# Routed experts: the up product in half-precision high and low parts, with scales found on the chip

## What was changed

The up product of an expert is no longer made in float32. Weights and tokens are scaled by a power of two, rounded to float16 (`high`), and what the rounding left is kept as a second float16 (`low`); three products (high by high, low by high, high by low) replace each float32 product, as `MEET` lists them. The power of two of each expert is found on the chip: ScalarE squares the expert's up weights with a running sum, TensorE adds the sums of the 128 partitions, VectorE makes a power of two from the exponent's bits. The inverse scale goes into the silu and into the multiplication behind it. The first two experts' sums and that of the tokens are made during `routing`; those of expert e+2 during expert e, and the high and low parts of expert e+1 during expert e. Column blocks go in pairs (three of 320 results in place of six of 160), linear and gate half each in a bank of its own. All results are turned on TensorE. In `routing`, 4 squares over tokens and 6 over weights are added on ScalarE, two small matmuls on TensorE behind the last block's up product, and a chain of ten small operations on VectorE at its end.

The core of the diff (the routing part and declarations cut):

```diff
+def half_exponent(nc, bits, to, at, n):
+    top = BIAS + TOP + (BIAS - 1) // 2 - 0.5
+    return nc.vector.tensor_scalar(bits[:, to:to + n], bits[:, at:at + n], -0.5, float((top + 1) * (1 << MANTISSA)), ALU.mult, ALU.add)
...
 # TensorE
+                def sum_squares(e):
+                    pe.wait_ge(s_sq, FIRST_SQ + (e - AHEAD + 1) * PAIRS)
+                    pe.wait_ge(s_x, e * 3)
+                    nc.tensor.matmul(square_sums, ones[:], marks[:, MARK_SQ + e * PAIRS:MARK_SQ + (e + 1) * PAIRS],
+                                     start=True, stop=True).then_inc(s_ss, 1)
+
+                def up(e, i):
+                    n = e * PAIRS + i
+                    pe.wait_ge(s_wlo, FIRST_WEIGHTS + n + 1)
+                    for s_, to, free in ((1, gate_bank(n), (s_silu, FIRST_SILU + n - 1)), (0, lin_bank(n), (s_mid, n - 1))):
+                        if n > 1:
+                            pe.wait_ge(*free)
+                        for f in range(2):
+                            for k in range(KD):
+                                for w, x in MEET:
+                                    last = nc.tensor.matmul(to[:, f * CAP:(f + 1) * CAP], w1[w][e % 2][:, i, k, s_, f * P:(f + 1) * P],
+                                                            xe[x][e % 2][:, k], start=(k == 0 and w == 0 and x == 0),
+                                                            stop=(k == KD - 1 and x == 1))
+                        last.then_inc(s_pre, 1)
...
+                    up(e, 0)
+                    up(e, 1)
+                    if e + 1 < NE:
+                        turn_in(e + 1)
...
+                    up(e, 2)
+                    if e:
+                        turn_out(e - 1)
...
+                    down(e, range(0, 4))
+                    if e + AHEAD < NE:
+                        sum_squares(e + AHEAD)
+                    down(e, range(4, KF)).then_inc(s_y, 1)
 # ScalarE
+                def weights_high(e, i):
+                    act.wait_ge(s_w[e % RING], (e // RING + 1) * 16)
+                    act.wait_ge(s_sc, scale_steps(e, 3))
+                    wait(act, s_pre, ((e - 2) * PAIRS + i + 1) * 2)
+                    nc.scalar.activation(w1[0][e % 2][:, i], up_piece(ring[e % RING], i), ACT.Copy,
+                                         scale=marks[:, MARK_S + e:MARK_S + e + 1]).then_inc(s_whi, 1)
+
+                def weights_squared(e, i):
+                    act.wait_ge(s_w[e % RING], (e // RING + 1) * 16)
+                    act.wait_ge(s_sq, FIRST_SQ + (e - AHEAD) * PAIRS + i)
+                    at = MARK_SQ + e * PAIRS + i
+                    nc.scalar.activation(squares[:], up_piece(ring[e % RING], i), ACT.Square, accum_out=marks[:, at:at + 1]).then_inc(s_sq, 1)
...
+                    silu(e, 0)
+                    if ahead:
+                        weights_high(e + 1, 0)
+                    if after:
+                        weights_squared(e + AHEAD, 0)
+                    silu(e, 1)
+                    if ahead:
+                        tokens_high(e + 1)
...
+                        weights_high(e + 1, 1)
+                    if after:
+                        weights_squared(e + AHEAD, 1)
+                    silu(e, 2)
...
+                    if after:
+                        weights_squared(e + AHEAD, 2)
+                    if ahead:
+                        weights_high(e + 1, 2)
                     act.wait_ge(s_y, e + 1)
 # VectorE
+                def weights_low(e, i):
+                    dve.wait_ge(s_whi, FIRST_WEIGHTS + e * PAIRS + i + 1)
+                    nc.vector.scalar_tensor_tensor(out=w1[1][e % 2][:, i], in0=up_piece(ring[e % RING], i), scalar=marks[:, MARK_S + e:MARK_S + e + 1],
+                                                   in1=w1[0][e % 2][:, i], op0=ALU.mult, op1=ALU.subtract).then_inc(s_wlo, 1)
...
+                    gated(e, 0)
+                    if ahead:
+                        turn_late(e + 1)
+                        weights_low(e + 1, 0)
+                    gated(e, 1)
+                    if ahead:
+                        tokens_low(e + 1)
+                        weights_low(e + 1, 1)
+                    gated(e, 2)
+                    if e:
                         weigh(e - 1)
+                    if after:
+                        scale_total(e + AHEAD)
+                        scale_half(e + AHEAD)
+                    if ahead:
+                        weights_low(e + 1, 2)
+                    if after:
+                        scale_power(e + AHEAD)
+                        scale_inverse(e + AHEAD)
```

More of the change, by code:

```diff
@@ L47, with up_piece, power_only, inverse_of @@
 MEET = ((0, 0), (1, 0), (0, 1))
+UP = KD * 2 * FFN
+PAIRS = KF // 2
+EXP_BITS, BIAS, MANTISSA = 0x7f800000, 127, 23
+TOP = 14
+LEAST = 1e-18
+MARK_S, MARK_INV, MARK_SQ = 0, NE, 2 * NE
+MARK_XSQ = MARK_SQ + NE * PAIRS
+MARK_X, MARK_XINV = MARK_XSQ + B, MARK_XSQ + B + 1
+def up_piece(v, i):
+    return v[:, 0:UP].rearrange("p (k s c f) -> p c k s f", k=KD, s=2, c=PAIRS)[:, i]
+def half_exponent(nc, bits, to, at, n):
+    top = BIAS + TOP + (BIAS - 1) // 2 - 0.5
+    return nc.vector.tensor_scalar(bits[:, to:to + n], bits[:, at:at + n], -0.5, float((top + 1) * (1 << MANTISSA)), ALU.mult, ALU.add)
+def power_only(nc, bits, to, at, n):
+    return nc.vector.tensor_scalar(bits[:, to:to + n], bits[:, at:at + n], EXP_BITS, None, ALU.bitwise_and)
+def inverse_of(nc, marks, bits, to, at, n):
+    return nc.vector.tensor_scalar(bits[:, to:to + n], bits[:, at:at + n], -1.0, marks[:, MARK_XINV:MARK_XINV + 1], ALU.mult, ALU.add)
 def keep_busy(nc, to, ones_bf, rows, n):
@@ L203, in gather @@
                     in_offset=bass.IndirectOffsetOnAxis(ap=idx[u][c][:, 0:1], axis=0)).then_inc(s_got[u], 16)
-        base_sems = routing(nc, sem, A, bank, xT, hist, ident, ones, ones_bf, idle_rows, slot_row, (turn, sw1, sw2), s_wg, s_sw, load_experts, gather,
-                tok, ctx_rows, out, s_base)
+        base_sems, up_sems, scale_sems = routing(nc, sem, A, bank, xT, hist, ident, ones, ones_bf, idle_rows, slot_row, (turn, sw1, sw2), s_wg, s_sw, load_experts, gather,
+                tok, ctx_rows, out, s_base, ring, s_ew)
         ring += [sb(f"ring{u}", [P, WROW]) for u in range(AHEAD, RING)]
-        experts(nc, sem, A, bank, ident, ring, s_ew, got, last_rows, s_got, gather, name_rows, out, s_base, xT, hist, base_sems)
+        experts(nc, sem, A, bank, ident, ones, turn[:].rearrange("p k c -> p (k c)"), ring, s_ew, got, last_rows, s_got, gather, name_rows, out, s_base, xT, hist, base_sems, up_sems, scale_sems)
 def gru(nc, sem, A, bank, xT, hist, ident, ones, ones_bf, condT, slot_row, s_x, s_const, load_ffn_up, load_ffn_down, load_next,
@@ L1456, in _, with routing @@
                 dve.wait_ge(s_add, KD + B * TOP0 * KD)
-def routing(nc, sem, A, bank, xT, hist, ident, ones, ones_bf, idle_rows, slot_row, weights, s_wg, s_w, load_next, gather, tok, ctx_rows, out, s_out):
+def routing(nc, sem, A, bank, xT, hist, ident, ones, ones_bf, idle_rows, slot_row, weights, s_wg, s_w, load_next, gather, tok, ctx_rows, out, s_out, ring, s_ew):
     with ExitStack() as own:
@@ L1469, in routing @@
         turn, sw1, sw2 = weights
+        marks = turn[:].rearrange("p k c -> p (k c)")
+        bits = marks.bitcast(U32)
         vrev = t("vrev", [P, TH])
@@ L1500, in routing @@
         s_sum = sem("base_summed")
+        s_sq, s_ss, s_sc = sem("rows_and_weights_squared"), sem("squares_summed"), sem("scale_chain_of_weights")
         up = [(bank[0], bank[1]), (bank[2], bank[3])]
@@ L1597, in _ @@
                             nc.tensor.transpose(bank[7][0:CAP - P, 0:P], order[:, 1, P:CAP], ident[:]).then_inc(s_ot, 1)
+                    if b == B - 1:
+                        pe.wait_ge(s_tok, len(CAPS))
+                        pe.wait_ge(s_sq, B + AHEAD * PAIRS)
+                        nc.tensor.matmul(bank[6][:, 0:B], ones[:], marks[:, MARK_XSQ:MARK_XSQ + B], start=True, stop=True)
+                        nc.tensor.matmul(bank[7][:, 0:AHEAD * PAIRS], ones[:], marks[:, MARK_SQ:MARK_SQ + AHEAD * PAIRS],
+                                         start=True, stop=True).then_inc(s_ss, 1)
                     for d in range(KD):
@@ L1653, in _ @@
                             high_weights(f + 3)
+                        if b == 0 and f < B:
+                            if f:
+                                act.wait_ge(s_sq, f)
+                            nc.scalar.activation(orow[:, 0].rearrange("p (k j) d -> p k (j d)", k=KD), hist[:, :, f], ACT.Square,
+                                                 accum_out=marks[:, MARK_XSQ + f:MARK_XSQ + f + 1]).then_inc(s_sq, 1)
+                        if 1 <= b <= AHEAD and f < PAIRS:
+                            act.wait_ge(s_dense, GROUPS)
+                            act.wait_ge(s_ew[b - 1], 16)
+                            n_sq = (b - 1) * PAIRS + f
+                            if n_sq:
+                                act.wait_ge(s_sq, B + n_sq)
```

(189 more changed lines are left out.)

5 lines of the change are left out of this document (2 added, 3 removed).

## The computation

```python
NUM_EXPERTS = 64; FFN = 768; CAPACITY = 160          # H = 256
shared_out = _swiglu(x, shared_w1, shared_w2)
gates = softmax(x @ wg.T); w_topk, idx_topk = top_k(gates, 8)
# buf[e, rank] = x[token], the first 160 tokens of each expert
h = jnp.einsum('ech,efh->ecf', buf, expert_w1)       # 160x256 by 256x1536: the up product
x1, x2 = jnp.split(h, 2, axis=-1)
out = jnp.einsum('ecf,ehf->ech', x1 * jax.nn.silu(x2), expert_w2)   # the down product
# each row of out, times its gate, is added to its token's row of shared_out
```

## Where the time went without the edit

| what | value |
|---|---|
| time, median of 3 (range) | 2120.77 us (2119.76 to 2120.81) |
| span of the profiled execution | 2122.2 us (the timed executions stand in the row above) |
| TensorE matmul busy, whole span | 2086.9 us, 98% |
| VectorE, ScalarE, GpSimd busy, whole span | 74%, 48%, 20% |
| the experts, 1600 to 1800 us: matmul, VectorE, ScalarE busy | 200.00, 156.41, 52.29 us of 200 |
| the same stretch: granted TensorE clock, DMA share, GB/s | 1.00 (2.4 GHz), 0.83, 274 |

### Its profile

How to read it: one execution, slowest core, us unless ns; L and a number is a source line. 1 busy time by engine, 2 the same in 40 slices (tenths; PEclk the granted TensorE clock), 3 DMA queues, 4 the chain that set the end, 5 groups by cost and what they waited for, 6 DMA issues and landing times. The chain is left out here.

```text
span 2122.2 us, 80906 instructions
## 1 busy us (share of the span) xinstructions
PE 2086.9 (98%) x32737; PEld 1965.7 (93%) x32746; DVE 1567.4 (74%) x9004; ACT 1025.7 (48%) x3981; POOL 415.2 (20%) x560
## 2 busy tenths in 40 slices
PE   8999999999999999999999999999999999999997
PEld 7899999999999999999778888767999999999997
DVE  7887778787887787888745655592777777777775
ACT  4665565665665665655546767432222222222221
POOL 0000000000000000000000000444555555555553
PEclk6555555555555555555699999999999999999999
DMA  3001000000000000000003221404788888888882
GB/s 128 4 4 44 4 4 4 4 4 4 4 4 4 4 4 4 4 4 4 3 1 128 80 100 60 157 21 181 264 277 280 264 275 284 267 271 281 273 264 59
DMA packets 55543, 213.59 MB, mean 101 GB/s; under 512 B 11579, under 2 KB 40961, under 8 KB 46977
## 3 DMA queue, kind: packets, MB, share of 16 engines
q1 hardware_dynamic: 36276, 184.41, 23.6%
q0 software_dynamic: 17408, 23.61, 5.9%
q10 hardware_dynamic: 1484, 0.40, 0.1%
HBM read 192.82 MB, written 15.57 MB: 98 GB/s over the span
## 5 line engine op out<-in xcount | busy, mean ns | idle before, releaser
L1902 PE MATMUL bank<-xe,ring 128*128 128x160 f32 x3072 | 439.8, 300 | 0.7 <-DVE xe L1960 0.7
L1902 PEld LDWEIGHTS bank<-xe,ring 128*128 128x128 f32 x3072 | 423.9, 190 | 0.9 <-issue 0.9
L1953 DVE STREAM_TRANSPOSE turned<-ye 32x64 f32<-32x64 f32 x1240 | 291.0, 235 | 16.1
L871 PEld LDWEIGHTS bank<-keep_part,Us 128*128 128x128 f16 x6120 | 273.4, 111 | 0.4 <-issue 0.4
L1666 POOL MEMSET cum<- 128x320 f32 x1 | 0.4, 364 | 1333.5 <-POOLq L1056 1333.5
L1938 ACT ACTIVATE gate_f<-bank 128x160 f32<-128x160 f32 x384 | 116.4, 303 | 287.9 <-PE bank L1902 282.6
L871 PE MATMUL bank<-keep_part,Us 128*128 128x4 f16 x6120 | 255.5, 169 | 0.0
L1843 POOL DMA_INDIRECT out_rows<-res,to_row x128 | 192.3, 1502 | 251.3 <-issue 231.0
L871 PE MATMUL bank<-raw,Us 128*128 128x4 f16 x6132 | 240.3, 167 | 1.0 <-issue 1.0
L514 ACT ACTIVATE r_h<-bank 128x8 f32<-128x8 f32 x512 | 92.7, 181 | 276.1 <-PE bank L871 275.6
L1913 PE MATMUL bank<-mid,ring 128*128 128x160 f32 x1536 | 221.3, 301 | 2.7 <-issue 2.7
(11 more groups left out here) (281 smaller groups left out, 4048.9 us busy)
## 6 DMA issues: line engine op xcount, KB each, us to landing
ring<-in_ew SPq DMA_DIRECT2D x64, 2304.0 KB
raw<-in_L_cond_ew SPq DMA_DIRECT2D x16, 1024.0 KB, 7.0
ctx_rows<-rows SPq DMA_DIRECT2D x2, 1280.0 KB, 6.7
dense_w<-in_L_ffn_W SPq DMA_DIRECT2D x2, 1024.0 KB, 9.4
dense_w<-in_L_cond_sw SPq DMA_DIRECT2D x2, 1024.0 KB, 6.3
out_rows<-res,to_row POOLq DMA_INDIRECT x128
xT<-in_xT SPq DMA_DIRECT2D x2, 864.0 KB, 10.7
dense_w<-in_sw1T SPq DMA_DIRECT2D x1, 1536.0 KB, 9.9
```

The lines of the kernel that those rows point to most:

```text
L871: last = nc.tensor.matmul(pre[g][q][:, jj, m, :], Us[:, g, p, k, m * P:(m + 1) * P], x[part][:, k * B:(k + 1) * B], start=False, stop=Fals ...
L1902: last = nc.tensor.matmul(bank[f % UPS][:, s_ * CAP:(s_ + 1) * CAP], w1[u][:, k, s_ * FFN + f * P:s_ * FFN + (f + 1) * P], xe[e % 2][:, k] ...
L1953: last = nc.vector.transpose(y[:, :, q, :], ye[e % 2][q * SQ:(q + 1) * SQ, :, j * SQ:(j + 1) * SQ])
```

## Timing with the edit

New time over old: 0.985, so faster.

The kernel after takes 2089.02 us (median, 2087.55 to 2090.22) beside 2120.79 us before: a ratio of 0.985, with a 95% interval of 0.9838 to 0.9862. It is 31.8 us faster; the forecast was 10.

A forecast was written before the change was run, and what follows sets the result against it. TensorE was taken as the bound at 10.00 us an expert; a 9.75 us chain through ScalarE gives 15 us back over 62 experts, less about 5 for the first: 10 us faster, 2110 us, range 2070 to 2148.

The forecast's parts named there:

- the up product: On TensorE, 72 half-precision passes at an estimated 0.072 us replace 48 passes, falling from 6.5 to 5.2 us an expert.
- TensorE's own work: TensorE's work per expert without waits, with four transposes and the sum of squares added: falls to about 9.3 us.
- VectorE's load: VectorE's work per expert, estimated to stay near 8.3 us.
- which chain closes last: Inside the down product, TensorE waits for ScalarE's three squares for expert e+2; this chain sets 9.75 us an expert.
- the length of that chain: From expert start through ScalarE's squares to the down product's end: 9.75 us, 0.25 under the kernel before.
- ScalarE's part: Three silus, two high parts, three squares with reads and the token copy on ScalarE: 7.3 us less small overlaps.
- the first gate half: Opening of the chain, from the start of an expert: about 1.05 us.
- the sum: TensorE's sum of squares of expert e+2, inside the down product after all three squares: 0.3 us.
- the rest of the down product: On TensorE behind the sum of squares, where four float32 products remain: 1.1 us.
- the first expert's price: First expert splits weights before its product, and its ScalarE waits for the third expert's weights: costs about 5 us.
- The rival with a faster ScalarE: If ScalarE is quicker than its rows, TensorE's own work sets the pace: near 2075 us; no separate chance given.

## Review

### Why the prediction was right in its direction and too small

**The main cause.** The kernel is 31.8 us faster because 72 half-precision passes of 160 columns (0.069 us each, 4.98 us an expert) replace 48 float32 passes (0.136 us, 6.53) on TensorE, which was the bound with 10.00 us an expert. With only those passes put back to float32, on stand-in tokens and with all else of the change kept, the kernel took 2165.17 us: 76 us more. The rest of the change is a cost, 45 us over the kernel before: the four transposes of results and the sum of squares on TensorE, 0.66 us an expert. Of these 45 us, 40 are the 61 experts. The passes give 1.55 us an expert, the rest takes 0.66, and 0.33 goes into a wait: 10.00 becomes 9.45.

**Right: the up product and TensorE's own work.** The forecast had 5.2 us for the half-precision passes and 9.3 us for TensorE's own work; they are 4.98 and 9.12 (the latter from the run without the third square, where TensorE had no gap). VectorE's load, forecast as 8.3 us an expert, is 8.2 (174.11 us of 200, at 9.45 an expert).

**Right: which chain closes last.** The forecast said that TensorE would wait inside the down product for the third of ScalarE's three squares of the up weights, since the sum of squares stands between its 16th and 17th pass. Three quarters of the result transposes taken away, 0.33 us of TensorE's time ahead of that sum, left the time at 2087.86 us; leaving out the third square, work of another engine, gave 2067.32. With both out the time was 2057.62, so the transposes do count once ScalarE does not hold the sum.

**Wrong: the length of that chain, the term that was mis-sized.** The forecast put the whole chain at 9.75 us an expert; it is 9.41 in the expert that the trace was read for (from 1696 us) and 9.45 in the mean. The step that failed is ScalarE's part, between the first gate half and TensorE's sum: 7.3 us by the forecast, 6.96 by the trace (1696.19 to 1703.15). The other terms came out near: the first gate half 1.04 us (1.05), the sum 0.24 (0.3), the rest of the down product 1.17 (1.1). The forecast added durations, of three silus, two high parts, three squares with their reads and the token copy, and took off only 0.1 for overlaps. In the trace after, start to start, these steps take 6.80 us (1696.19 to 1702.99): a silu 0.41 to 0.43, not 0.44; a high part 1.04; a square with its read 1.04, not 1.2. Each record contains about 0.1 us in which the next instruction already runs: a square of 1.04 us is followed by its read after 0.95, the read of 0.19 by the next operation after 0.09. So the read of the accumulator adds little. A silu's record is longer than was assumed (0.51 to 0.53 us, not 0.44), and still the next operation starts 0.41 to 0.43 us after it. The Trainium skill, page "ScalarE: Activation LUTs", section "What ACT_TABLE_LOAD costs", states that an operand read per partition adds about 93 ns and that back-to-back operations overlap by about 93 ns. This trace agrees, with means of 1144 ns for a high part (scale from memory) and 1052 for a square, and both at a pace of 1.04 us. The 0.30 us between 9.75 and the mean of 9.45, times 61 experts, are 18 of the 22 us by which the gain was forecast too small.

**Open: the first expert's price.** The forecast took off 5 us for it. The new waits are there: TensorE waits 3.01 us for the split weights, and again 3.03 us where ScalarE stood for the DMA of the third expert's weights. In the two profiled executions the third expert's token transposes start at the same time all the same (1480.27 and 1480.29 us), as the kernel before lost as much there: its TensorE waited 2.71 us, for nothing that the profile shows, and after that ran at a lower clock for longer. These are the stretches from 1470 us of before and then of after, with the granted clock third from the end (1.00 is 2.4 GHz; the other level is 1.2 GHz, and 0.63 to 0.69 are stretches with some of both):

```profile
1470.00:1475.00 5.00, 2.98 (x11) 2.99 (x12) 0.32 (x1) 0.30 (x1) 2.91 (x9) 0.63 0.96 344
1475.00:1480.00 5.00, 5.00 (x28) 5.00 (x27) 0.61 (x2) 1.04 (x3) 0.00 (x0) 0.69 0.93 317
```

```profile
1470.00:1475.00 5.00, 3.46 (x16) 3.46 (x17) 3.23 (x6) 5.00 (x11) 4.08 (x8) 0.66 0.88 334
1475.00:1480.00 5.00, 5.00 (x61) 4.96 (x60) 2.95 (x9) 3.98 (x7) 2.71 (x4) 1.00 0.83 259
```

Before, the 14 float32 passes behind the wait took 3.89 us (1472.02 to 1475.91), 0.278 each, twice their 0.136 at 2.4 GHz: the granted clock there was 0.50, 1.2 GHz; the 24 behind them took 4.4 us, not 3.3. After, the 16 passes from 1472.45 us took 3.21 us, 0.20 each, and those from 1476.97 us ran at full pace. But this pair cannot price the start: that execution of the kernel before lasted 3 to 4.5 us longer than seven timed ones. By the timed medians the account is 33.5 us from the 61 experts and 3.2 from the end, less 4.9 that no trace places, which would be about the 5 that was forecast. No run took the start apart, so whether this term was right stays open. The end, of which the forecast said nothing, brought 3.2 us, a part of it the 62nd expert's gain.

**The rival with a faster ScalarE.** The forecast gave about 2075 us if TensorE's own work set the pace. That figure leaves out its 5 us for the first expert: 0.7 us for each of 62 experts and those 5 make about 2082. ScalarE was faster than the rows that it was reckoned from, and still closed last; with its third square left out TensorE's own work did set the pace, at 9.12 us and not 9.3, and the time was 2067.32 us.

### What to carry to other kernels

Size a chain across engines by the starts of consecutive instructions, not by adding durations: the twelve records of ScalarE's part here add up to 8.06 us and take 6.80 from start to start. A chain that was forecast 0.3 us too long made a gain of 0.55 us an expert look like 0.25. Where two engines come out nearly level, take work from each alone and from both: work removed from the bound engine ahead of a wait may turn into wait (here 0.33 us an expert became 1.2 us of time over the whole kernel), and a wait can cost more than its gap (the small sum took 0.24 us in place of 0.14, as its weights loaded only behind the wait). A cheap reduction that TensorE makes for another engine belongs where its operands are surely ready: with the third square left out, and the wait with it, the kernel took 21.7 us less. Moving the sum to a later place was not tried. And hold the span of a profiled execution against the timed ones before reading a few microseconds from a pair of traces: here it was 3 to 4.5 us off.

### What was not expected of the hardware

The read of the accumulator, a record of 0.19 us, added only about 0.09 us to the pace, and a square with its read took no longer than a high part without one (1.04 us each). A wait on TensorE cost more than its gap: the sum of squares took 0.24 us at the end of a wait, where its weights started to load with it, and 0.14 us without one, where they started 0.14 us ahead of it. And three half-precision products took 76% of the time of the one float32 product that they replace (4.98 of 6.53 us), while the mean of one pass's record, 233 ns, says nothing of its pace of 69 ns.
